# A causal attention and FP4 feed-forward layer on eight cores: the residual split moved to TensorE and ScalarE, quantisation in eight VectorE steps, a transposed output projection, six runs in place of eight

## The chip, the cores and the metric

The kernel runs on the 8 cores of one Trainium2 chip, every core doing one eighth of the rows and no core talking to another. The time of an execution is device time in microseconds (us) of the slowest core. A profiled execution has that time too, and beside it the span of each core from its first to its last instruction. Engines are named as in the profile: PE is TensorE (PEld its weight loads), DVE is VectorE, ACT is ScalarE, POOL is GpSimd, SP is SyncE, which issues most transfers.

## What is computed

One layer for 2048 tokens of 128 values, in float32:

```
x = x + attention(layernorm(x))     # 16 heads of 8, causal, exact row maximum subtracted, Wo behind it
x = x + ffn(layernorm(x))           # gate and up 128 -> 352, silu(gate) * up, down 352 -> 128

def fp4_quant_dequant(x):           # on the input and the weight of all three products of the ffn
    xb = x in blocks of 16
    scale = max(max(|xb|) / 6, 1e-12)
    xn = xb / scale
    idx = searchsorted([0.25, 0.75, 1.25, 1.75, 2.5, 3.5, 5.0], |xn|)
    return [0, 0.5, 1, 1.5, 2, 3, 4, 6][idx] * sign(xn) * scale
```

The grid of eight values decides what a rounding error costs, so attention is computed with more than bf16 precision: q and k are split into three bf16 parts each.

## The kernel before

Core c owns the 256 query rows c, c+8, c+16, ..., as two segments of 128 rows, and reads all 2048 keys in four chunks of 512. All instructions of an engine stand in one list, in an order that a planner in the file works out when the program is built: `make_orders` plays the steps of `all_steps` on six clocks (one for each engine and one for transfers), with the durations of `stages`, the dependences of `needs`, a priority for each step (`rank`) and a patience for each engine (`PATIENCE`). Each engine then executes its list strictly in order, waiting on semaphores. Seven of the eight PSUM banks are handed out by the same planner; the eighth holds the running sum of the products with V.

- **Front.** For the own rows ("q") and each key chunk (0 to 3): load `x_q` or `x_sb`, statistics (`stats`, `mean_var`) on DVE, `rstd` on POOL, `xn` on DVE, transposes to `xn_T`, projection by PE into a bank. Then the split into three bf16 parts `parts`: part 1 is a cast of the projection, `qk_rest` is the projection less part 1 (step `rest_1`), part 2 a cast of that, part 3 the rest less part 2. Casts are on ACT, subtractions on DVE (`SPLIT_ON_VEC`: q, 0, 1, 2) or POOL (chunk 3). Six transfers of 128 KB for each block ("spreads") then lay the parts out head by head in `QP` and `KP`, from two queues (SP's and POOL's). All loads of x and the feed-forward weights are issued in the first 4 us, chunk 1 from ACT's queue.
- **Scores and maxima.** A unit is one quad of heads (four) times one range of query groups of 32 rows. PE computes its scores bank by bank (512 columns, L1159) and adds the causal mask by a product with `strip_mask` (L1164). DVE reduces each bank to a maximum per row (`part_max`, L1024), and a unit to `neg_max` (L1031). POOL splits it into bf16 parts (L895 to L901), PE writes them into a row of `QP` (`max_T`, L1235, copied by ACT at L982).
- **Probabilities.** A run is a quad and a range of groups. For each key tile of 128, PE computes the transposed scores less the maximum (`prob`, L1180), ACT takes the exponential (`probs`, L932), POOL clears what lies above the diagonal (L851), and PE multiplies with V in float32 (`pv`, L1207, nine columns a head: eight values and a column of ones). The sum of a run goes to `acc_sb` (`acc`, L938).
- **Output of attention.** PE transposes `acc_sb` back to rows (`out_T`, L1240); DVE adds 1e-8 to the denominators, inverts them and multiplies (`den`, `rden`, `attn`, L1071 to L1077, 4 denominators a row and quad); once all quads of a segment are there, PE transposes `attn` (L1244), ACT copies it, PE multiplies with Wo (L1247), DVE adds x.
- **Feed-forward.** For each segment: statistics, `f_rstd` on POOL, `fx` (L1095), quantisation of x in two halves (jobs ("x", segment, half)), transpose, gate and up products (L1260), tanh on ACT, silu times up on DVE (`th`, `hg`), quantisation of h in two halves, transpose (L1267), down product (L1275), sum with x (`y_sb`), store. The weights are quantised on the chip too: two jobs `w` and one `wd`.
- **Quantisation.** `quantise` has nine steps: block maximum, scale, its reciprocal, scaled value, then the power of two of the value by masking its exponent bits, maximum with 1 and product with 1.5 x 2^22, add, subtract, product with the scale. Step 8 of the `w` jobs and steps 6 to 8 of the `h` jobs of segment 0 are on POOL, all others on DVE.
- **Warming products.** Where the planner leaves PE idle before, between or after work, it puts products of `ident_b` with itself (L1129), whose result nobody reads.

The runs before, and the order of the units in them:

```
RUNS = [(0, 2, 3), (0, 2, 2), (0, 4, 1), (0, 4, 0), (2, 8, 2), (2, 8, 3), (4, 8, 0), (4, 8, 1)]   # first group, last group, quad
```

## Time and profile before

| | |
|---|---|
| median of 3 runs | 110.99 us (110.61 to 112.05) |
| the profiled execution | 111.48 us |
| its span, slowest core (core 6) | 109.7 us |
| spans of the eight cores | 107.5 to 109.7 us |
| busy, share of the span: PE, DVE, ACT, POOL | 89%, 83%, 64%, 46% |
| chain of waits, share: DVE, PE, transfers | 49%, 35%, 7% |
| granted PE clock, by core | 0.984 to 1.0 of 2.4 GHz |

The span starts at the first instruction; what lies around it in the profiled execution is 1.8 us. Times in the views are us from the start of the span. A busy PE is not PE at its peak: matmuls are pipelined, so the duration of one is longer than the step from one to the next. The step is what counts, and it is read from the start times. The same holds, by 0.1 us or so, for DVE and ACT.

### The profile page before, as it was taken

Reading aid. Unit: us, or ns where it says so; the run is one execution under the profiler, and the core shown is the slowest. Engines: PE = TensorE matmul, PEld = TensorE weight load, DVE = VectorE, ACT = ScalarE, POOL = GpSimd, SP = SyncE. Lnnn points to the kernel's source line nnn. Section 1 sums busy time; section 2 is a strip of 40 time slices with the busy share of each in tenths; the row PEclk is TensorE's granted clock in tenths of the full one; section 3 lists DMA queues with packets and bytes.
Section 4 is the critical chain, followed back from the end, with each engine's and each line's share of the span. In section 5 each row is a group of like instructions: output and inputs, shape, how many; then the busy total and the mean of one; then the engine's idle time right before and its main releaser. Section 6 shows DMA issues by size and latency. Waiting matters only on the chain.

```text
span 109.7 us, 5480 instructions; the slowest of 8 cores (107.5 to 109.7 us)
## 1 busy us (share of the span) xinstructions
PE 97.3 (89%) x2315; PEld 76.3 (70%) x2315; DVE 91.2 (83%) x284; ACT 70.1 (64%) x160; POOL 50.9 (46%) x162
## 2 busy tenths in 40 slices
PE   2969999989978998699999999979899797929997
PEld 2958777757657774576776667868668565919896
DVE  4838999698999999999999999999957706994941
ACT  3970347937846967299998798969898773002220
POOL 7553659736968644501561144616662250209000
PEclk9999999999999999999999999999999999999999
DMA  1986085898630200000000000000000000000000
GB/s 22 256 254 197 3 215 160 254 269 215 182 106 0 54 9 6 0 6 0 6 0 6 6 0 6 6 6 6 6 0 6 6 0 0 6 0 0 6 24 24
DMA packets 4823, 6.38 MB, mean 58 GB/s; under 512 B 640, under 2 KB 3712, under 8 KB 4800
## 3 DMA queue, kind: packets, MB, share of 16 engines
q1 hardware_dynamic: 4032, 4.21, 14.1%
q0 software_dynamic: 480, 1.31, 4.2%
q10 hardware_dynamic: 288, 0.52, 2.0%
q8 instruction: 18, 0.29, 1.1%
q14 instruction: 5, 0.04, 0.1%
HBM read 1.98 MB, written 0.13 MB: 19 GB/s over the span
## 4 chain that ended last, share of the span: by engine, by line
DVE 49%; PE 35%; DMA 7%; issue 3%; ACT 3%; POOL 1%; SPq 0%; ACTq 0%
DVE part_max L1024 37%; DMA x_sb<-x_keys 7%; PE ps L1129 6%; PE ps L1207 5%; PE ps L1180 5%; PE ps L1226 4%; PE ps L1230 3%; PE ps L1260 2%; PE ps L1275 2%; DVE stats L1042 2%; PE ps L1220 1%; PE ps L1159 1%; DVE neg_max L1031 1%; ACT probs L932 1%; DVE xn L1052 1%
## 5 line engine op out<-in xcount | busy, mean ns | idle before, releaser
L932 ACT ACTIVATE probs<-ps 128x384 f32<-128x384 f32 (+6 forms) x104 | 42.8, 453 | 8.6 <-PE ps L1180 6.2
L1024 DVE TENSOR_REDUCE part_max<-ps 128x1 f32<-128x512 f32 (+2 forms) x74 | 44.2, 669 | 0.4 <-PE ps L1159 0.4
L1180 PE MATMUL ps<-QP,KP 128*32 128x256 bf16 (+11 forms) x704 | 34.8, 249 | 1.0 <-issue 0.7
L1159 PE MATMUL ps<-KP,QP 128*32 128x512 bf16 (+1 forms) x320 | 28.6, 360 | 1.1 <-DVE part_max L1024 0.6
L1207 PE MATMUL ps<-probs,V 128*9 128x128 f32 (+11 forms) x704 | 27.9, 248 | 0.6 <-POOL probs L851 0.6
L851 POOL TENSOR_SCALAR_AFFINE_SELECT probs<-probs 128x64 f32<-128x64 f32 (+1 forms) x72 | 18.6, 270 | 18.2 <-ACT probs L932 17.0
L1180 PEld LDWEIGHTS ps<-QP,KP 128*32 128x32 bf16 x704 | 18.6, 96 | 7.0 <-DVE part_max L1024 1.8
L1129 PE MATMUL ps<-ident_b 128*128 128x128 bf16 x298 | 20.7, 230 | 2.0 <-POOL ident_b L838 2.0
L1129 PEld LDWEIGHTS ps<-ident_b 128*128 128x128 bf16 x298 | 19.6, 104 | 2.7 <-POOL ident_b L838 2.0
L1207 PEld LDWEIGHTS ps<-probs,V 128*9 128x9 f32 x704 | 16.0, 90 | 3.7 <-POOL probs L851 0.9
L1159 PEld LDWEIGHTS ps<-KP,QP 128*32 128x32 bf16 x320 | 9.8, 95 | 4.3 <-DVE part_max L1024 1.2
L1164 PE MATMUL ps<-strip_mask,ident_b 128*32 128x256 bf16 x128 | 8.9, 272 | 0.0
L982 ACT CAST QP<-ps 3x512 bf16<-3x512 f32 (+1 forms) x10 | 4.9, 494 | 3.2 <-PE ps L1235 3.0
L895 POOL CAST neg_parts<-neg_max 128x4 bf16<-128x4 f32 (+1 forms) x10 | 2.3, 226 | 9.2 <-DVE neg_max L1031 9.2
L1226 PE MATMUL ps<-xn_T,wa 128*128 128x512 f32 (+1 forms) x10 | 5.1, 596 | 0.2
L1235 PE MATMUL ps<-ident_b,neg_parts 128*3 128x128 bf16 x32 | 3.4, 218 | 2.0 <-DVE part_max L1024 1.7
L860 POOL TENSOR_TENSOR rstd<-var_eps,minus_half 128x4 f32<-128x4 f32 (+1 forms) x5 | 5.0, 1002 | 0.4
L946 ACT CAST parts<-qk_rest 128x512 bf16<-128x512 f32 x5 | 3.1, 618 | 3.3 <-DVE qk_rest L719 2.3
L1230 PEld LDWEIGHTS ps<-wa,xn_T 128*128 128x128 f32 x32 | 4.2, 193 | 1.4 <-issue 1.4
L882 POOL DMA_DIRECT2D KP<-parts x8 | 4.5, 561 | 0.6 <-ACT parts L952 0.6
L1220 PE MATMUL ps<-ident,xn 128*128 128x128 f32 x18 | 3.6, 297 | 1.1 <-DVE xn L1052 1.1
L1052 DVE TENSOR_SCALAR xn<-x_sb,mean_var,rstd 128x128 f32<-128x128 f32 x16 | 4.5, 351 | 0.1
(106 smaller groups left out, 128.7 us busy)
## 6 DMA issues: line engine op xcount, KB each, us to landing
KP<-parts SPq DMA_DIRECT2D x16, 128.0 KB, 2.8
KP<-parts POOLq DMA_DIRECT2D x8, 128.0 KB, 2.9
x_sb<-x_keys SPq DMA_DIRECT2D x3, 256.0 KB, 7.7
QP<-parts SPq DMA_DIRECT2D x4, 128.0 KB, 2.6
wgu_in<-w_gate_up SPq DMA_DIRECT2D x1, 352.0 KB, 7.2
wa<-w_attn ACTq DMA_DIRECT2D x1, 256.5 KB, 4.4
x_sb<-x_keys ACTq DMA_DIRECT2D x1, 256.0 KB, 7.5
QP<-parts POOLq DMA_DIRECT2D x2, 128.0 KB, 2.8
```

Source lines behind the costliest of these rows:

```text
L851: nc.gpsimd.affine_select(out=newest, in_=newest, compare_op=ALU.is_ge, fill=0.0, base=CORES - 1, pattern=[[0, heads], [CORES, SUB]], chan ...
L860: nc.gpsimd.tensor_tensor(rstd[:, k, 0:t], var_eps[:, k, 0:t], minus_half[:, 0:t], ALU.pow).then_inc(rstd_done, 1)
L932: nc.scalar.activation(probs[:, i % P_RING, 0:n], ps[:, bank_of[step], 0:n], ACT.Exp).then_inc(prob_done, 1)
L1024: ins = nc.vector.tensor_reduce(maxima[:, slots[0]:slots[-1] + 1:slots[-1] - slots[0] or 1], pieces, AX_X, ALU.max)
L1052: nc.vector.tensor_scalar(xn[:, n, t], tokens[:, t], mean_var[:, n, t, 0:1], rstd[:, n, t:t + 1], ALU.subtract, ALU.mult).then_inc(xn_done, 1)
L1129: pe.matmul(ps[:, ACC_BANK, OWN:OWN + P], ident_b[:], ident_b[:], start=True, stop=True, skip_group_check=True)
L1159: mm = pe.matmul(ps[GROUP * h:GROUP * (h + 1), slot, col:col + w], QP[:, 2 * g + k, head, GROUP * r:GROUP * (r + 1)], KP[:, 2 * g + k, k0: ...
L1164: mm = pe.matmul(ps[GROUP * h:GROUP * (h + 1), slot, col - STRIP:col], ident_b[:, 0:GROUP], strip_mask[:], start=False, stop=True, skip_gr ...
L1180: mm = pe.matmul(tile[c:c + GROUP, k * w:(k + 1) * w], KP[:, pair, kt * P + c:kt * P + c + GROUP], QP[:, pair, :, subs.start * SUB:subs.st ...
L1207: mm = pe.matmul(ps[rows:rows + DH + 1, ACC_BANK, end - n:end], V1[:, kt, g * QUAD + h, :], probs[:, i % P_RING, h % heads * n:(h % heads ...
L1226: mm = pe.matmul(bank[:, 0:w], wq if a[0] == "q" else wk, xn_T[:, n, 0:w], start=True, stop=True)
L1230: mm = pe.matmul(bank[:, t * P:(t + 1) * P], xn_T[:, n, t * P:(t + 1) * P], wv, start=True, stop=True)
```

## The change

- **Runs.** Eight become six; the two quads that were cut at group 2 now each have one run over all eight groups. The scores to be reduced are the same; they now fill 72 banks of 512 columns where there were 70 of 512 and 4 of 256. Masks of two half banks are added by one product of 512 columns.
- **Split.** `qk_rest` is gone. The projection stays in its PSUM bank; a cast makes part 1, PE subtracts it in the bank by a product with `minus_ident_b`, the next cast makes part 2, PE subtracts that, the third cast makes part 3. Seven of the fifteen casts are on DVE (`CASTS_ON_VEC`), eight on ACT. The scale of q moves into the weights (`wq_heads`).
- **Layer norm.** `xn` of chunks 0, 1 and 3 moves from DVE to ACT (`NORM_ON_ACT`), with a small DVE step `norm_bias` ahead of it.
- **Loads.** Chunks 1, 2 and 3 are issued by SP once chunk 0 has landed; the feed-forward weights behind the spreads of chunk 3, and behind them a new array `wo_in` (Wo padded to the layout of `acc_sb`).
- **Output of attention.** No transposes: 1e-8 is added as a bias of the copy to `acc_sb`; a product with `den_rows` puts each head's denominator in all of its rows; DVE inverts 128 or 256 columns out of PSUM (`rden`) and multiplies (`attn`, which is transposed already); four products with `wo_in` accumulate in one bank, three of them (`proj_0`) ahead of the last run.
- **Quantisation.** Eight steps, all on DVE. The masking pair (and, or) gives 1.5 x 2^22 times the power of two directly; the maximum joins the addition and the subtraction. For x, `f_rstd` enters with the scale, so that `fx` no longer waits for it.
- **Planner.** The priority is now the length of the way to the end plus a small bias; scores may hold five banks and probabilities two (before: three and one); durations and latencies in its tables are changed. The order of all lists is therefore new.

```diff
-EXPONENT = 0x7F800000
+TWO_OR_FOUR = 0x40800000
+TO_ROUND_BASE = 0x0B400000
-Q_STEPS = 9
+Q_STEPS = 8
-RUNS = [(0, 2, 3), (0, 2, 2), (0, 4, 1), (0, 4, 0), (2, 8, 2), (2, 8, 3), (4, 8, 0), (4, 8, 1)]
+RUNS = [(0, 4, 1), (0, 4, 2), (0, 8, 0), (0, 8, 3), (4, 8, 1), (4, 8, 2)]
-SPLIT_ON_VEC = ("q", 0, 1, 2)
-WEIGHTS_BEHIND = len(UNITS) - 1
-POOL_JOBS = {"w": (8,), "wd": (), "x": (), "h": (6, 7, 8)}
-ACT_LOADS = (1,)
+CASTS_ON_VEC = (("q", 0), ("q", 2), (0, 0), (1, 0), (1, 2), (2, 0), (3, 1))
+NORM_ON_ACT = (0, 1, 3)
+WEIGHTS_BEHIND = len(UNITS) - 3
+POOL_JOBS = {"w": (), "wd": (), "x": (), "h": (), "last h": ()}
-BANK_SHARE = {"score": 3, "prob": 1}
+BANK_SHARE = {"score": 5, "prob": 2}
...
+        def cast(eng, copy, step):
+            kind, b = step
+            part = ("proj", "part_2", "part_3").index(kind)
+            if kind == "proj":
+                eng.wait_ge(shared_filled, filled(step))
+            else:
+                eng.wait_ge(rest_filled, rest_no[step] + 1)
+            copy(parts[:, block_no(b), part], ps[:, bank_of["proj", b]]).then_inc(cast_done[kind][cast_engine(b, part)], 1)
...
             elif i == 1:
-                ins = unit.tensor_scalar(scale, amax, 1.0 / 6.0, 1e-12, ALU.mult, ALU.max)
+                sixth = f_rstd[:, job[1]:job[1] + 1] if of_x else 1.0 / 6.0
+                ins = unit.tensor_scalar(scale, amax, sixth, 1e-12, ALU.mult, ALU.max)
...
             elif i == 4:
-                ins = unit.tensor_scalar(m.bitcast(I32), a.bitcast(I32), EXPONENT, None, ALU.bitwise_and)
+                ins = unit.tensor_scalar(m.bitcast(I32), a.bitcast(I32), TWO_OR_FOUR, TO_ROUND_BASE, ALU.bitwise_and, ALU.bitwise_or)
             elif i == 5:
-                ins = unit.tensor_scalar(m, m, 1.0, ROUND_BASE, ALU.max, ALU.mult)
+                ins = unit.scalar_tensor_tensor(out=a, in0=m, scalar=ROUND_BASE, in1=a, op0=ALU.max, op1=ALU.add)
             elif i == 6:
-                ins = unit.tensor_tensor(a, a, m, ALU.add)
-            elif i == 7:
-                ins = unit.tensor_tensor(a, a, m, ALU.subtract)
+                ins = unit.scalar_tensor_tensor(out=a, in0=m, scalar=ROUND_BASE, in1=a, op0=ALU.max, op1=ALU.subtract)
...
                 elif kind == "load":
                     c = a[0]
+                    if c > 0:
+                        sp.wait_ge(x_loaded[0], 16)
                     sp.dma_start(x_sb[:, c], x_keys[c]).then_inc(x_loaded[c], 16)
...
+                elif kind == "ln_norm":
+                    act.wait_ge(bias_done, bias_no["ln_bias", b] + 1)
+                    for t in range(block_tiles(b)):
+                        nc.scalar.activation(xn[:, n, t], tokens[:, t], ACT.Identity, scale=rstd[:, n, t:t + 1],
+                                             bias=norm_bias[:, n, t:t + 1]).then_inc(xn_done["act"], 1)
...
+                elif kind in ("part_2", "part_3"):
+                    wait_cast(pe, b, part)
+                    pe.matmul(ps[:, bank_of["proj", b]], minus_ident_b[:], parts[:, block_no(b), part], start=False, stop=True,
+                              skip_group_check=True).then_inc(rest_filled, 1)
...
-                    nc.vector.tensor_scalar(den[:, run, 0:n], heads[:, :, :, DH], DEN_EPS, None, ALU.add).then_inc(den_done, 1)
-                    nc.vector.reciprocal(rden[:, run, 0:n], den[:, run, 0:n]).then_inc(rden_done, 1)
+                    nc.vector.reciprocal(rden[:, g, cols], ps[:, bank_of[step], 0:n]).then_inc(rden_done, 1)
+                    nc.vector.tensor_tensor(attn[:, g, cols], acc_sb[:, g, cols], rden[:, g, cols],
+                                            ALU.mult).then_inc(shared_drained["vec"], 1)
...
                 elif kind == "f_norm":
-                    vec.wait_ge(f_rstd_done, m + 1)
-                    nc.vector.tensor_scalar(fx[:, m], x1[:, m], f_mean_var[:, m, 0:1], f_rstd[:, m:m + 1],
+                    vec.wait_ge(f_means_done, m + 1)
+                    nc.vector.tensor_scalar(fx[:, m], x1[:, m], f_mean_var[:, m, 0:1], 1.0 / 6.0,
                                             ALU.subtract, ALU.mult).then_inc(f_norm_done, 1)
...
+                    elif kind == "norm_out":
+                        mm = pe.matmul(bank[:, 0:len(segs) * P], den_rows[:], acc_sb[:, g, segs[0] * P:(segs[-1] + 1) * P],
+                                       start=True, stop=True)
+                    elif kind in ("proj_0", "out_proj"):
+                        for run in runs_done:
+                            wait_drained(pe, ("norm_out", run))
+                            mm = pe.matmul(bank[:, 0:D], attn[:, g, m * P:(m + 1) * P], wo_in[:, g],
+                                           start=(run == runs_of(m)[0]), stop=(kind == "out_proj"), skip_group_check=True)
```

Three places where the lists move. Line numbers are those of the kernel that is listed, so that L1024 of before and L1040 of the changed one are the same statement.

DVE between the last but one `neg_max` and the quantisation of `wd`, before: the reductions of the last unit stand in one piece, and both `w` jobs behind them.

```order
L1031 TENSOR_REDUCE neg_max<-part_max 128x4
L1024 TENSOR_REDUCE part_max<-ps 128x1 x12
L1024 TENSOR_REDUCE part_max<-ps 128x2
L1031 TENSOR_REDUCE neg_max<-part_max 128x4
L772 TENSOR_REDUCE q_scale<-wgu_in 128x22 x2
L774 TENSOR_SCALAR q_scale<-q_scale 128x22 x2
```

The same place now, the last unit and what follows:

```order
L1047 TENSOR_REDUCE neg_max<-part_max 128x4
L798 SCALAR_TENSOR_TENSOR q_a<-q_m,q_a 128x352 x2
L1040 TENSOR_REDUCE part_max<-ps 128x1 x2
L800 SCALAR_TENSOR_TENSOR q_a<-q_m,q_a 128x352
L1040 TENSOR_REDUCE part_max<-ps 128x1 x2
L800 SCALAR_TENSOR_TENSOR q_a<-q_m,q_a 128x352
L1040 TENSOR_REDUCE part_max<-ps 128x1 x2
L802 TENSOR_TENSOR wgu_in<-q_a,q_scale 128x352
L1040 TENSOR_REDUCE part_max<-ps 128x1 x6
L802 TENSOR_TENSOR wgu_in<-q_a,q_scale 128x352
L1040 TENSOR_REDUCE part_max<-ps 128x2
L1047 TENSOR_REDUCE neg_max<-part_max 128x4
```

The sixteen steps of the two `w` jobs have moved in among the reductions of the last two units; behind the last `neg_max` stand only the `wd` job and, new, the four inversions of 256 and 128 columns.

PE behind the last `max_T` (the products `ident_b,neg_parts`), before: most of two runs of probabilities is still to come, and the transposes of `acc_sb`.

```order
L1235 MATMUL ps<-ident_b,neg_parts 3x128 x4
L1180 MATMUL ps<-QP,KP 32x256 x8
L1207 MATMUL ps<-probs,V 9x48 x4
L1207 MATMUL ps<-probs,V 9x32 x4
L1207 MATMUL ps<-probs,V 9x16 x4
L1240 MATMUL ps<-ident,acc_sb 128x128 x5
L1180 MATMUL ps<-QP,KP 32x256 x8
L1207 MATMUL ps<-probs,V 9x128 x4
L1180 MATMUL ps<-QP,KP 32x256 x8
L1207 MATMUL ps<-probs,V 9x128 x8
```

The same place now:

```order
L1267 MATMUL ps<-ident_b,neg_parts 3x128 x4
L1223 MATMUL ps<-probs,V 9x128 x16
L1196 MATMUL ps<-QP,KP 32x64 x8
L1223 MATMUL ps<-probs,V 9x128 x4
L1196 MATMUL ps<-QP,KP 32x32 x8
L1196 MATMUL ps<-QP,KP 32x256 x24
L1223 MATMUL ps<-probs,V 9x128 x8
```

One run has only its last products left there, and one whole run follows. From there to the last product with V, the widths of the groups of eight of L1180 (now L1196) add up to 5888 columns before and 3296 now, those of the groups of four of L1207 (now L1223) to 3296 and 3072.

DVE at the very end, before: both halves of the last segment interleaved, nothing of the first segment behind them.

```order
L790 TENSOR_TENSOR hg<-q_a,q_scale 128x176
L788 TENSOR_TENSOR q_a<-q_a,q_m 128x176
L1115 TENSOR_TENSOR y_sb<-ps,x 128x128
L790 TENSOR_TENSOR hg<-q_a,q_scale 128x176
L1115 TENSOR_TENSOR y_sb<-ps,x 128x128
```

And now: the second segment's h is quantised, and behind it the last five instructions of the first segment's.

```order
L800 SCALAR_TENSOR_TENSOR q_a<-q_m,q_a 128x176 x2
L802 TENSOR_TENSOR hg<-q_a,q_scale 128x176 x2
L798 SCALAR_TENSOR_TENSOR q_a<-q_m,q_a 128x176
L800 SCALAR_TENSOR_TENSOR q_a<-q_m,q_a 128x176 x2
L802 TENSOR_TENSOR hg<-q_a,q_scale 128x176 x2
L1130 TENSOR_TENSOR y_sb<-ps,x 128x128 x2
```

PE accordingly transposes and multiplies the second segment first and the first one last, four L1306 and four L1314 each.

## Rows read from the trace of the kernel before

**Rows 1.** The page: GB/s moved, in 40 slices of 2.74 us.

```profile
GB/s 22 256 254 197 3 215 160 254 269 215 182 106 0 54 9 6 0 6 0 6 0 6 6 0 6 6 6 6 6 0 6 6 0 0 6 0 0 6 24 24
```

**Rows 2.** The chain that ended last: start us, duration us, what.

```profile
1.25 7.30 DMA x_sb<-x_keys
...
62.37 7.79 DVE part_max L1024 x13
...
71.56 0.22 PE ps L1235
...
89.79 0.49 PE ps L1207 x24
```

**Rows 3.** Transfers: issuing queue, count, KB each, median us from issue to landing.

```profile
KP<-parts SPq DMA_DIRECT2D x16, 128.0 KB, 2.8
...
x_sb<-x_keys SPq DMA_DIRECT2D x3, 256.0 KB, 7.7
...
x_q<-x_own SPq DMA_DIRECT2D x1, 128.0 KB, 4.2
```

**Rows 4.** Timeline of DVE, front: start us, us, line, operation, out<-in, count.

```profile
8.57 0.87 DVE L1042 BATCH_NORM_STATS2 stats<-x_sb 128x6 f32<-128x128 f32 x4 [0.92 <-DMA x_sb<-x_keys]
...
11.52 1.12 DVE L1052 TENSOR_SCALAR xn<-x_sb,mean_var,rstd 128x128 f32<-128x128 f32 x4
...
18.75 0.69 DVE L728 TENSOR_TENSOR parts<-qk_rest,parts 128x512 bf16<-128x512 f32 x1
```

**Rows 5.** Timeline of PE, front: the first scores.

```profile
22.55 0.40 PE L1159 MATMUL ps<-KP,QP 128*32 128x512 bf16 x4 [0.34 <-DMA KP<-parts]
```

**Rows 6.** Timeline of DVE around the quantisation of the weights.

```profile
70.27 0.94 DVE L772 TENSOR_REDUCE q_scale<-wgu_in 128x22 f32<-128x352 f32 x2
...
73.06 0.59 DVE L784 TENSOR_SCALAR q_m<-q_m 128x352 f32<-128x352 f32 x2
73.56 0.95 DVE L786 TENSOR_TENSOR q_a<-q_a,q_m 128x352 f32<-128x352 f32 x2
...
75.30 0.51 DVE L772 TENSOR_REDUCE q_scale<-wd_in 128x22 f32<-128x352 f32 x1
```

**Rows 7.** Groups by form: the inversions (busy us, mean ns of one).

```profile
L776 DVE RECIPROCAL q_scale<-q_scale 128x11 f32<-128x11 f32 x4 | 0.8, 218 | 0.0
...
L776 DVE RECIPROCAL q_scale<-q_scale 128x22 f32<-128x22 f32 x3 | 0.7, 261 | 0.0
...
L776 DVE RECIPROCAL q_scale<-q_scale 128x4 f32<-128x4 f32 x4 | 0.6, 178 | 0.0
```

**Rows 8.** Busy us and instructions (x) of each engine in three stretches.

```profile
core 6: us, PE busy (x) PEld busy (x) DVE busy (x) ACT busy (x) POOL busy (x), PEclk, DMA share, GB/s
22.55:44.80 22.25, 19.45 (x583) 13.80 (x584) 21.65 (x44) 14.66 (x39) 13.99 (x52) 1.00 0.36 96
44.80:71.56 26.76, 26.51 (x799) 19.21 (x800) 26.55 (x53) 23.23 (x56) 10.17 (x49) 1.00 0.01 4
71.56:90.29 18.73, 16.78 (x548) 13.16 (x548) 13.06 (x57) 15.79 (x39) 8.27 (x22) 1.00 0.02 4
```

**Rows 9.** Timeline of PE, behind the last `max_T` and at the end.

```profile
75.13 0.39 PE L1180 MATMUL ps<-QP,KP 128*32 128x256 bf16 x8
75.35 0.39 PE L1207 MATMUL ps<-probs,V 128*9 128x128 f32 x8
...
102.16 1.13 PE L1275 MATMUL ps<-wd_T,hq_T 88*128 88x128 f32 x8
```

**Rows 10.** Timeline of DVE, the end.

```profile
93.32 0.29 DVE L1085 TENSOR_TENSOR x<-ps,x_q 128x128 f32<-128x128 f32 x1
...
104.23 0.34 DVE L786 TENSOR_TENSOR q_a<-q_a,q_m 128x176 f32<-128x176 f32 x1
104.48 0.34 DVE L790 TENSOR_TENSOR hg<-q_a,q_scale 128x176 f32<-128x176 f32 x1
...
107.45 0.29 DVE L1115 TENSOR_TENSOR y_sb<-ps,x 128x128 f32<-128x128 f32 x1 [1.93 <-PE ps L1275]
```

More of the change, by code:

```diff
@@ L151, in segs_done, with runs_of @@
     return [s for s in range(SEGS) if lo < GROUPS * (s + 1) <= hi]
[L154 to L155 removed]
+def runs_of(m):
+    return [i for i in range(len(RUNS)) if m in segs_done(i)]
 def units_of(run):
@@ L318, in needs @@
         if i > 0:
-            return after("quant", job, i - 1, extra=SAME_ENGINE)
+            return after("quant", job, i - 1, extra=SAME_ENGINE) + (after("f_rstd", job[1]) if job[0] == "x" and i == 1 else [])
         if job[0] in "xh":
```

449 lines of the change are left out of this document (230 added, 219 removed).

## The prediction

> **What bounds the kernel now.** I read the slices, the chain of waits, the timelines of DVE and PE, then busy time by stretch. The span of 109.7 us falls into four stretches, each with its own limit. *Front*, to 22.6 us: the first link of the chain is the load of chunk 0, issued at 1.25 and landed at 8.55 [rows 2]; statistics, norm, projection, split and spreads follow, and the first score starts at 22.55 [rows 5]. *Maxima*, to the last `max_T` at 71.56: DVE reduces without a break, 13 banks in 7.79 us, 0.60 us each [rows 2]. PE is full as well: from 44.8 to 71.56 it is busy 26.51 of 26.76 us [rows 8]. Its columns can be counted: a group of eight L1180 of 256 columns takes 0.22 us, as does a group of L1207 of 128 [rows 9], and a bank of scores of 512 takes 0.22. Counted so, the lists hold 25.5 us of columns in those 26.8 us, a ratio of 1.05. *Last runs*, 71.56 to 90.28, where the last product with V ends [rows 2]: 18.7 us for 13.6 us of columns, ratio 1.37; ACT is busy 15.8 of them with exponentials [rows 8]. *End*: a serial chain through DVE until `y_sb` starts at 107.45 [rows 10], then the store, to 109.7.
>
> **The change, front.** Only `x_q`, chunk 0 and the attention weights (577 KB) are in flight first. The slices show 255 GB/s from about 2.7 us on [rows 1], so 577 KB are through at 5.0; I take 5.3 for chunk 0, 3.2 us earlier. Chunks 1 to 3 are issued at 5.4 to 6.7. The first bytes come 1.7 us or so after an issue and 768 KB take 3.0 us, so that all have landed by 10.2 if they share the rate. Before, chunk 0 landed 7.3 us after its issue though it was nearly first, and the median of the three on SP's queue is 7.7 [rows 2, 3]: they share. I take 9.7 for chunk 1. The Trainium skill ("DMA: Bandwidth & Descriptors", Queues, rings and completion order) says that each DMA engine consumes its descriptors in ring order; by that, chunk 1 would be there at about 8.7 and the sum 1 us lower. The trace speaks for sharing, so the sum goes by it.
>
> Then I walk the new lists, in which DVE waits in order. Statistics of chunk 0 end at 7.7 (0.87 us and the aggregation, 1.25 in all [rows 4]); those of chunk 1 end at 10.9; the first cast of q behind them at 11.5; PE's subtraction of it stands ahead of the projection of chunk 0, which so ends at 13.1; casts of chunk 0: DVE to 13.8, ACT to 15.9 (behind a subtraction on PE and the copy of chunk 1), ACT to 17.5 (behind two copies of V). Before, part 3 was ready at 19.4 [rows 4] and the scores began 3.1 us later; the spreads keep their 2.8 us [rows 3], so the first score starts at 20.6, **2 us earlier**. DVE's own list reaches its first reduction at 20.95 (the third cast of chunk 1 is ahead of it). Norms on ACT give DVE 3 x 1.12 us back [rows 4]; the casts cost what the subtractions did, 0.6 us each.
>
> **Maxima.** From 20.95: 72 reductions x 0.60 = 43.1; seven `neg_max` ahead of the last reduction 1.2; one cast 0.6; and now both `w` jobs. Their steps without the last took 5.03 us behind the last maximum [rows 6]. The step that goes is the cheap one: two L784 are 0.50 us from start to start, but the masking pair leaves two steps of two inputs at 0.87 a pair, as L786 [rows 6], so seven steps cost 4.5 and the product on DVE that POOL did 0.9: 5.4. With 0.5 for stalls the last reduction ends at 71.75 and the last `max_T` starts 1.4 later, as before: **73.15**, 1.6 us later than before. DVE gains nothing here; what it gained in front goes into the quantisation. PE must have done 46.1 us of columns by then, against 42.5; from the fourth `max_T` (28 reductions and four `neg_max` on, about 40.1) they are 30.4 in 33.0 us, a ratio of 1.08. That is above the 1.05 shown, so DVE stays the limit, narrowly.
>
> **Last runs.** This is where the gain is. Behind the last `max_T` PE has 10.7 us of columns and not 13.6 (3296 for 5888 in L1180, 3072 for 3296 in L1207, 2.6 for 2.8 of the rest), and ACT, in proportion to the widths of L1180, 9 us of work for 15.8. Two probability banks let PE and ACT overlap. At 1.15 times the columns, with the wait for the last masks included, it is 12.5 us: the last product with V ends at **85.65**, 4.6 us earlier. Bounds: 11.3 (ratio 1.05) and 14.7 (ratio 1.37).
>
> DVE's cover there: `wd_in` is behind four inversions. The trace has no inversion of 128 columns. From 4 to 22 columns one grows from 178 to 261 ns [rows 7], 4.6 ns a column, and from 11 to 22 3.9; I take 4.1, so 0.7 us for 128 and 1.2 for 256. The low end is one column a cycle as in a reduction, 0.3 us; the high end doubles the slope. At 4.1 DVE has `wd` ready at 81.0 and PE asks for it at 81.4; the x job of segment 0 is done at 85.5, and the last inversion is wanted at 86.7. Both fit by less than 1.5 us. The Trainium skill ("VectorE: DVE Perf Modes", the 8-slice pipeline walkthrough) tells that the reciprocal runs an iterative divide with a repeat count of 8. Read as eight cycles a column it would double the slope; the rows show half of it, and I go by them.
>
> **End**, from 85.65. Accumulator, `norm_out`, inversion, product and one product with `wo_in` replace inversion of 4, two transposes and two copies: x of segment 1 starts 2.6 us after the last product with V, and 3.0 before [rows 10]. Then DVE, in order: statistics, `fx`, maxima 1.55; silu of segment 0 1.25; seven steps of x 1.7; the first steps of h of segment 0 2.1; silu of segment 1 1.25; its h 3.35; the five instructions left of segment 0 1.25 (0.25 each from start to start [rows 10]). That is 15.05 us, where h was ready at 15.2 before: the step saved is spent on what POOL did. And then segment 0 has to pass PE behind segment 1's down product (1.13 us for both halves [rows 9]), so that `y_sb` starts 18.0 us after the last product with V, against 17.2. **The end gets 0.9 us longer**: 103.7, and 2.25 for the sum and the store: span 105.95.
>
> **Sum**: the last `max_T` 1.6 later (the front's gain is in that), last runs 6.2 shorter, end 0.9 longer: span 109.7 - 3.75 = 105.95, with the 1.8 us around it 107.7 for the profiled execution of 111.5. That one stands 0.5 above the median of the runs, so **107.3**.
>
> **Rivals.**
> - *As summed*, 107.3, own range 105.8 to 108.9: 0.52.
> - *Chunk 1 lands in ring order, or inversions at 0.3 us*: 1 to 1.7 us less, 105.9. The landings before speak against the first, the slope of [rows 7] against the second. This is the page's rule on rings worked out here. 0.12.
> - *Loads land as late as before*, 7.7 us after issue [rows 3]: chunk 1 at 13.4, DVE stands before its statistics, everything 3.6 later: 110.9. Against it: before, four chunks and the weights were in flight. 0.10.
> - *Inversions at twice the slope*: 3.7 us more on DVE before the last one (two of 256, three of 128), less the 1.2 of slack, and 0.5 in the chain: 110.3. 0.08.
> - *PE becomes the bound between the maxima*. Probability banks are now whole (two heads of up to 256), scores may hold five of seven, and PE needs 1.08. At 1.21, its mean from 22.55 to 90.28 (67.7 us for 56.1), the last `max_T` is 3.8 later: 111.1. 0.11. Should it run as from 22.55 to 44.8, 22.25 us for 17.0, ratio 1.31, it is 6.8 later: **114.1, slower than before**; that begins at 1.22 and is 2% slower from 1.28. Against it: the 1.31 was at the front, with projections still to come and DVE ahead of PE. 0.05.
> - *The change does nothing* where it counts, because the six runs leave the same columns: excluded by the lists. Other losses: 0.02.
>
> **Numbers.** 107.3; the range takes in the inversions, both ends of the last runs and the middle rivals: 104.7 to 111.2. A difference of 2% is about what runs of this kernel can tell from none: faster is below 108.8, slower above 113.2. Faster: nearly all of the first case, the second and a bit of the others, 0.64; same 0.30; slower 0.06.
>
> **What would show it.** Chunk 0 landing near 5.3 and chunk 1 near 9.7; the first L1174 at 20.6 and the first L1040 near 21; no idle DVE ahead of L1040 after that; the last L1267 at 73; the last L1223 12.5 us later; L1092 of 128 columns at 0.7 us; last L1130 18 us behind the last L1223. I am wrong if DVE idles between maxima (PE's columns are the bound), or if the last runs take 15 us or more, because then the wait for exponentials, not the column count, sets them.

## The result: 5% slower, where 3% faster was forecast

| | before | after |
|---|---|---|
| median (range) of the runs taken side by side | 111.41 us (110.61 to 112.05) | 117.23 us (116.14 to 118.24) |
| ratio of the runs side by side, 95% interval | | 1.049 (1.036 to 1.062) |
| profiled execution, span of the slowest core | 111.5, 109.7 | 118.24, 116.4 |

Forecast were 107.3 us (0.967 of the 110.99 of before) and a range of 104.7 to 111.2. The ratio here and below leaves out executions in which one die ran disturbed, and the profiled execution of after (1.0 us above its median) is one of those; both holes shown below stand in undisturbed executions of the experiments too.

First the page of after: busy time and three of its rows of 40 slices (2.9 us each; PEclk is the granted clock of TensorE in tenths), then the chain that ended last.

```profile
span 116.4 us, 5155 instructions; the slowest of 8 cores (113.7 to 116.4 us)
...
PE 102.5 (88%) x2166; PEld 80.1 (69%) x2166; DVE 94.3 (81%) x259; ACT 69.0 (59%) x155; POOL 46.7 (40%) x159
...
PE   2999999899996699999999999964999951499999
...
DVE  5868694499999699999999999999919669959510
...
PEclk9999999999999999999999999999589999558999
...
PE 49%; DVE 39%; POOL 4%; issue 4%; ACT 3%; POOLq 0%; DVEq 0%
```

Two holes in PE's row, each with a fall of the granted clock behind it: at 77 to 80 us, and at 96 to 101. The kernel before had a mean clock of 1.000 on its slowest core, and 6.7 us less of span. Numbers are of the slowest core (core 4) where no other is named.

**Hole 1, behind the last `max_T`.** DVE there (start, duration, operation):

```profile
74.49 0.51 DVE L784 TENSOR_REDUCE q_scale<-wd_in 128x22 f32<-128x352 f32 x1
74.92 1.75 DVE L1092 RECIPROCAL rden<-ps 128x256 f32<-128x256 f32 x1
76.70 0.42 DVE L1094 TENSOR_TENSOR attn<-acc_sb,rden 128x256 f32<-128x256 f32 x1
77.04 0.95 DVE L1092 RECIPROCAL rden<-ps 128x128 f32<-128x128 f32 x1
...
78.23 0.95 DVE L1092 RECIPROCAL rden<-ps 128x128 f32<-128x128 f32 x1
...
79.43 1.75 DVE L1092 RECIPROCAL rden<-ps 128x256 f32<-128x256 f32 x1
...
81.55 0.17 DVE L787 TENSOR_SCALAR q_scale<-q_scale 128x22 f32<-128x22 f32 x1
```

And PE's waits from 75 to 97 us (total, times, longest):

```profile
PE ps L1196 <- DVE attn L1094: 2.6, 3, 1.1
```

Four `norm_out` products fill four of the seven shared banks one right behind the other. DVE needs 6.6 us, to 81.55, to invert and free them, and PE wants those same banks for the next scores of probabilities: it stands three times, 2.6 us in all. The windows (stretch, length, busy time of PE, PEld, DVE, ACT and POOL, granted clock, DMA share, GB/s) show the price of standing:

```profile
78.00:80.00 2.00, 0.57 (x22) 0.50 (x26) 1.94 (x4) 0.22 (x1) 0.33 (x2) 1.00 0.00 0
80.00:82.00 2.00, 1.24 (x44) 0.92 (x36) 1.93 (x4) 1.57 (x3) 0.00 (x0) 0.94 0.04 8
82.00:84.00 2.00, 2.00 (x48) 1.64 (x41) 1.86 (x5) 1.21 (x3) 0.00 (x0) 0.50 0.00 0
84.00:86.00 2.00, 2.00 (x81) 1.82 (x73) 0.63 (x2) 1.58 (x4) 0.00 (x0) 0.71 0.03 8
```

PE was busy for 0.57 of 2 us; then the clock is 0.50, the 1.2 GHz level, just when there is work again. The last product with V ends at 92.27, 16.5 us behind the last `max_T` (75.79, the first of its four products, as in the kernel before); 12.5 were forecast, 18.7 it was before [rows 8]. Over the eight cores it is 15.7 to 16.5 us, and it was 17.3 to 18.7.

**Hole 2, at the end.** PE from `gate_up` of segment 0 on:

```profile
95.08 1.36 PE L1299 MATMUL ps<-wgu_T,fxq_T 128*128 128x176 f32 x8
100.11 0.45 PE L1290 MATMUL ps<-ident,fx 128*128 128x128 f32 x1 [3.67 <-DVE fx L802]
101.00 2.69 PE L1299 MATMUL ps<-wgu_T,fxq_T 128*128 128x176 f32 x8 [0.45 <-ACT fxq_T L1004]
103.48 6.23 PE L1144 MATMUL ps<-ident_b 128*128 128x128 bf16 x90
109.55 0.60 PE L1306 MATMUL ps<-ident,hg 128*88 128x128 f32 x4
```

The same eight L1299 take 1.36 us and then 2.69, at a clock of 0.50. The 90 idle products L1144 behind them are slowed as well: they end at 109.5, and `h_T` of segment 1, whose input was ready at about 108, stands behind them. The kernel before had 51 such products in the gap in front of `f_T`; here there are none. The plan did put 25 idle steps there, but steps of the kind "start", which emit nothing once the first values were used. The last `y_sb` starts 21.3 us behind the last product with V (20.5 to 21.3 over the cores): 18.0 were forecast, 17.2 it was before [rows 10].

The 10.4 us between the forecast span (105.95) and this one (116.4) are: first reduction 1.3 later, maxima 1.3 longer, last runs 4.0, end 3.3, store 0.6. The 1.3 of the maxima belong to this core alone: on the other seven the stretch from the first reduction to the end of the last takes 50.9 to 51.1 us.

### The profile page after: what moved, and what is told of

Same layout as the page of the kernel before. It is cut to its first block, busy times and chain, and to the rows that moved or that the text cites. A ratio compares the mean times of both kernels' runs of the same rounds, so it can differ in the third digit from the quotient of the medians.

```text
span 116.4 us, 5155 instructions; the slowest of 8 cores (113.7 to 116.4 us)
## 1 busy us (share of the span) xinstructions
PE 102.5 (88%) x2166; PEld 80.1 (69%) x2166; DVE 94.3 (81%) x259; ACT 69.0 (59%) x155; POOL 46.7 (40%) x159
## 4 chain that ended last, share of the span: by engine, by line
PE 49%; DVE 39%; POOL 4%; issue 4%; ACT 3%; POOLq 0%; DVEq 0%
DVE part_max L1040 22%; PE ps L1144 15%; PE ps L1196 8%; PE ps L1223 7%; PE ps L1174 5%; DVE rden L1092 5%; PE ps L1299 2%; PE ps L1285 2%; PE ps L1314 2%; DVE parts L716 2%; DVE attn L1094 2%; POOL KP L905 1%; ACT xn L961 1%; PE ps L1180 1%; ACT probs L953 1%
## 5 line engine op out<-in xcount | busy, mean ns | idle before, releaser
L1040 DVE TENSOR_REDUCE part_max<-ps 128x1 f32<-128x512 f32 (+1 forms) x72 | 44.9, 683 | 2.7 <-PE ps L1180 1.7
L953 ACT ACTIVATE probs<-ps 128x512 f32<-128x512 f32 (+9 forms) x96 | 38.2, 482 | 10.6 <-PE ps L1196 7.8
L1196 PE MATMUL ps<-QP,KP 128*32 128x256 bf16 (+15 forms) x640 | 31.4, 266 | 4.7 <-DVE attn L1094 2.6
L1223 PE MATMUL ps<-probs,V 128*9 128x128 f32 (+15 forms) x640 | 27.6, 264 | 0.1
L1196 PEld LDWEIGHTS ps<-QP,KP 128*32 128x32 bf16 x640 | 18.2, 99 | 11.1 <-issue 4.0
L1144 PE MATMUL ps<-ident_b 128*128 128x128 bf16 x283 | 21.1, 240 | 2.2 <-POOL ident_b L854 2.2
L1144 PEld LDWEIGHTS ps<-ident_b 128*128 128x128 bf16 x283 | 19.8, 110 | 3.4 <-POOL ident_b L854 2.2
L1223 PEld LDWEIGHTS ps<-probs,V 128*9 128x9 f32 x640 | 17.1, 94 | 3.0 <-ACT acc_sb L968 0.7
L999 ACT CAST QP<-ps 3x512 bf16<-3x512 f32 x8 | 4.6, 578 | 7.8 <-PE ps L1267 7.6
L1092 DVE RECIPROCAL rden<-ps 128x128 f32<-128x128 f32 (+1 forms) x6 | 7.3, 1217 | 1.4 <-PE ps L1274 1.4
L1180 PE MATMUL ps<-strip_mask,ident_b 128*32 128x256 bf16 (+1 forms) x96 | 8.2, 308 | 0.0
L716 ACT CAST parts<-ps 128x512 bf16<-128x512 f32 x8 | 4.7, 587 | 2.1 <-PE ps L1232 1.8
L716 DVE CAST parts<-ps 128x512 bf16<-128x512 f32 x7 | 4.6, 680 | 1.3 <-PE ps L1256 1.3
L961 ACT ACTIVATE xn<-x_sb,norm_bias,rstd 128x128 f32<-128x128 f32 x12 | 4.9, 482 | 0.5 <-DVE norm_bias L1074 0.5
```

The lines of the kernel that those rows point to most:

```text
L716: copy(parts[:, block_no(b), part], ps[:, bank_of["proj", b]]).then_inc(cast_done[kind][cast_engine(b, part)], 1)
L953: nc.scalar.activation(probs[:, i % P_RING, 0:n], ps[:, bank_of[step], 0:n], ACT.Exp).then_inc(prob_done, 1)
L961: nc.scalar.activation(xn[:, n, t], tokens[:, t], ACT.Identity, scale=rstd[:, n, t:t + 1], bias=norm_bias[:, n, t:t + 1]).then_inc(xn_done ...
L1040: ins = nc.vector.tensor_reduce(maxima[:, slots[0]:slots[-1] + 1:slots[-1] - slots[0] or 1], pieces, AX_X, ALU.max)
L1092: nc.vector.reciprocal(rden[:, g, cols], ps[:, bank_of[step], 0:n]).then_inc(rden_done, 1)
L1144: pe.matmul(ps[:, ACC_BANK, OWN:OWN + P], ident_b[:], ident_b[:], start=True, stop=True, skip_group_check=True)
```

## Experiments

The theory: the two holes are 7.3 of these 10.4 us, and neither is work that the change computes. The rivals: the exponentials on ACT, or DVE's time itself, set the last runs; DVE's own chain sets the end. The experiments ran in three groups, each on one chip beside the kernel before. Ratios are to the kernel before, which had 111.8, 111.2 and 111.6 us in the three groups; kernels are compared by their ratios. "The stretch" is the time from the start of the last `max_T` to the end of the last product with V, "the tail" that from there to the start of the last `y_sb`, both on the slowest core. A line number can be two lower in a kernel whose edit takes lines out.

### Idle products in the gap

```diff
-WARM_STEPS = [... (("start", 64), ("x", 26), ("h", 26)) ...]
+WARM_STEPS = [... (("start", 29), ("x", 21), ("h", 26)) ...]
```

> The changed kernel with 29 instead of 64 idle products allowed at the start and 21 instead of 26 behind out_proj; nothing but the L1144 products moves: 63 stand between gate_up of segment 0 and f_T of segment 1, 78 (for 90) ahead of h_T, none at the very end. In the changed kernel PE is idle there from 96.44 to 100.11, the granted clock falls to 0.50 from 100 to 104, the eight L1299 of segment 1 take 2.69 us and the 90 products 6.23 us, ending 1.5 us after h of segment 1 is there. Theory (the empty gap costs the clock, and the slow clock costs the end): the clock stays at 1.00, L1299 takes 1.4 us, the products end before h, last y_sb 18.5 to 19 us after the last product with V in place of 21.3, the kernel 2.3 to 3.0 us faster than the change, about 114.5. Rival (the end is set by DVE's own chain, the products are cover only): last y_sb stays 21 us behind, time within 0.5 us of the change.

Measured: 113.48 us, ratio 1.015 (1.009 to 1.022) for 1.049, which is 3.8 us; 2.3 to 3.0 were expected. PE at the end:

```profile
95.77 3.68 PE L1144 MATMUL ps<-ident_b 128*128 128x128 bf16 x63
99.61 0.30 PE L1290 MATMUL ps<-ident,fx 128*128 128x128 f32 x1 [0.16 <-DVE fx L802]
100.36 1.43 PE L1299 MATMUL ps<-wgu_T,fxq_T 128*128 128x176 f32 x8 [0.45 <-ACT fxq_T L1004]
101.62 4.52 PE L1144 MATMUL ps<-ident_b 128*128 128x128 bf16 x78
106.09 0.65 PE L1306 MATMUL ps<-ident,hg 128*88 128x128 f32 x4
```

The eight L1299 are back at 1.43 us, and the last `y_sb` starts 18.3 us behind the last product with V (91.78 to 110.06), close to the 18.0 of the forecast. Hole 1 is as it was: the waits for `attn` are 2.6 us again and the stretch 16.1 us (75.67 to 91.77).

Two cores of this execution tell the wait and the clock apart. Core 5, in two windows:

```profile
76.00:78.00 2.00, 0.34 (x14) 0.12 (x8) 1.93 (x5) 0.46 (x2) 0.72 (x3) 1.00 0.00 0
...
80.00:82.00 2.00, 1.83 (x80) 1.79 (x84) 1.86 (x6) 1.54 (x4) 0.00 (x0) 1.00 0.00 0
```

On cores 5 and 7 the waits for `attn` are the same 2.5 and 2.6 us and the clock stays at 1.00 throughout: the stretch is 14.8 us. On the other six the clock falls to 0.50 and it is 15.5 to 16.5. Against the 11.5 us of the next two kernels, some 3.3 us of hole 1 are the banks, and 0.7 to 1.7 the clock.

### A copy for the inversion, and the true cost in the planner

```diff
-  nc.vector.reciprocal(rden[:, g, cols], ps[:, bank_of[step], 0:n])
+  nc.vector.tensor_copy(rden[:, g, cols], ps[:, bank_of[step], 0:n])
```

> The changed kernel with a copy in place of the six inversions L1092 (the output projection is then not divided by its denominators); all orders as in the changed kernel. There an inversion takes 0.95 us (128 columns) or 1.75 us (256), four norm_out hold four of seven banks while DVE works through 6.6 us, PE stands 2.6 us behind attn, and the granted clock falls to 0.50 from 82 to 84. Theory (the inversions' length is the cause of the late last product with V): a copy takes 0.2 to 0.4 us, the waits for attn go, the clock stays up, last max_T to last product with V 16.5 us falls to 12.5 to 13.5, the last inversion on the path gives 0.7 more, 4 to 5 us faster than the change, about 112.5. Rival A (exponentials on ACT set that stretch): it stays at 15 us or more, and the kernel gains 0.7 to 1.5 us. Rival B (the wait moves to w_T or wd_T): a new wait of over 1 us for the quantised weights.

The second leaves the inversions as they are and changes a number of the planner:

```diff
-        return ("pe", 0.05 + 0.22 * n), ("vec", 0.2 + 0.22 * n)
+        return ("pe", 0.05 + 0.22 * n), ("vec", (1.2, 2.2)[n - 1])
```

> The changed kernel with the planner's DVE cost of norm_out raised from 0.42 and 0.64 us to 1.2 and 2.2 us, near what inversion and product take in the trace; the same instructions, with other banks and another order behind the last max_T. Theory (the banks that norm_out holds, not DVE's time, starve PE): the waits for attn on PE go, the last product with V is 1.5 to 3 us earlier, and as much off the time, about 115. Rival (DVE's 6.6 us themselves set the stretch, because w_T and wd_T wait for the quantised weights behind them): the wait goes over to L1319 or L1330 and the time stays within 0.7 us.

Measured: 112.83 us (ratio 1.010, 1.005 to 1.016) and 112.89 us (1.010, 1.007 to 1.014): alike, 4.3 us under the change; for the second 1.5 to 3 were expected. The stretch is 11.5 us (76.21 to 87.73) and 11.6 (74.85 to 86.45), and in neither does PE wait for `attn` ahead of L1196. The second is the telling one, because DVE inverts there as long as ever. Its DVE, and its windows over the place of the hole:

```profile
73.98 1.75 DVE L1092 RECIPROCAL rden<-ps 128x256 f32<-128x256 f32 x1
...
79.43 0.95 DVE L1092 RECIPROCAL rden<-ps 128x128 f32<-128x128 f32 x1
```

```profile
76.00:78.00 2.00, 2.00 (x94) 1.99 (x87) 1.97 (x3) 2.00 (x7) 0.95 (x4) 1.00 0.03 8
78.00:80.00 2.00, 1.59 (x76) 1.32 (x64) 1.97 (x4) 2.00 (x5) 0.00 (x0) 1.00 0.00 0
80.00:82.00 2.00, 2.00 (x43) 1.82 (x43) 1.86 (x6) 2.00 (x6) 0.37 (x2) 1.00 0.04 8
```

DVE is full with inversions from 74 to 80.6, PE and ACT are all but full beside it, and the clock stays at 1.00. With the true cost the planner gives the probabilities banks that are free at that time: in the lists of the change the next three tiles of probabilities behind the last `max_T` take three of the four banks of `norm_out`; here the first two take other banks and the third the one that DVE frees first. So it was the banks that `norm_out` held, and not the length of the inversions by itself, that starved PE. The rival of the second, that `w_T` or `wd_T` would take the wait over, did not happen, but it was not tested cleanly: with the true cost the planner also moved `wd_T` out of the stretch. It stood ahead of the last products with V in the change (88.20) and stands behind them here:

```profile
90.06 0.60 PE L1330 MATMUL ps<-ident,wd_in 128*88 128x128 f32 x4
```

DVE, whose own order changed with it, ends `wd_in` only at 88.5 here, 2 us behind the last product with V. What `wd_T` would have cost at its old place with the inversions at full length, no run shows. The exponentials don't set the stretch: ACT is busy 9.2 of the 12 us from 74 to 86. Hole 2 is still in both kernels (a tail of 20.6 and 22.0 us).

### Both

> The planner's true cost of norm_out together with the idle products of the first of these runs. If both theories hold and their gains add: 4 to 5.5 us faster than the change, 112 to 113.5, still not faster than the kernel before by 2%. If they overlap (one clock drop behind both): no more than the larger one.

Measured: 110.36 us, ratio 0.980 (0.974 to 0.987). In hundredths of the ratio the gains alone were 3.4 and 3.9, together they are 6.9 (7.7 us), more than the 4 to 5.5 us expected and nearly their sum; the row PEclk has a 9 in all 40 slices. The stretch is 11.7 us (76.69 to 88.38), the tail 18.5.

### The copy once more, with the banks right

The edit of the copy on top of the last kernel.

> The kernel with both corrections (e4_both) and a copy in place of the six inversions (the output projection is not divided by its denominators). With the planner's old cost the copy brought the last product with V 11.4 us behind the last max_T; the true cost with full inversions brought the same 11.4 to 11.5. Theory (the banks were the harm, the length of an inversion is hidden once they are right, but for the last): the stretch stays at 11.2 to 11.6 us; only the last inversion, 0.96 us against 0.2, lies on the path, and the kernel is 0.6 to 1.0 us faster than e4_both. Rival (DVE's time behind the last maximum is the limit as well): w_T and wd_T come earlier and 2 us or more are gained.

(The kernel leaves the division out.) Measured: 109.17 us, ratio 0.984 (0.978 to 0.989), not to be told from 0.980: the 0.6 to 1.0 us expected don't show in the time, and the 2 us or more of the rival are excluded. In the traces (slowest core) the stretch is 11.4 us for 11.7 and the tail 18.1 for 18.5; `x` of segment 1 starts 3.5 us behind the last product with V, and 3.8 with inversions. So the inversions themselves, with the banks right, cost about 0.7 us there, and are little of the loss.

### Where the loads' time comes from

These are the kernel with both corrections, with the order of the loads changed and nothing else. In the first all chunks of x are issued one behind the other:

```diff
                     c = a[0]
-                    if c > 0:
-                        sp.wait_ge(x_loaded[0], 16)
                     sp.dma_start(x_sb[:, c], x_keys[c]).then_inc(x_loaded[c], 16)
```

> e4_both without the wait of chunks 1 to 3 for chunk 0: all loads are issued one behind the other, every order as in e4_both. There chunk 0 is in by 6.1 us and the first score starts at 21.7. Theory (the loads share the rate, so the wait brings chunk 0 forward): chunk 0 lands at 8 us or later, as in the kernel before, the first score starts 1.5 to 2 us later, DVE ends its maxima 1 to 2 us later, time 1 to 2 us more, about 112. Rival (the spreads, which now land 4 us behind their issue, limit the front): the first score moves by under 0.7 us and the time by under 0.5.

Measured: 109.52 us, ratio 0.986 (0.982 to 0.991); the first score at 21.73, where it was 21.67. Three more chunks in flight cost chunk 0 nothing that matters: over the eight cores it lands 3.3 to 4.7 us after its issue, and 3.3 to 4.9 with the wait. The wait, which the change added and on which the forecast built its 3.2 us, does nothing. Two more runs ask what then made chunk 0 late in the kernel before. The first also issues the feed-forward weights straight behind chunk 3, the second then moves chunk 1 to ACT's queue:

```diff
     if kind == "load_wf" and eng == "sp":
-        return [need for r, _ in spreads(CHUNKS - 1) for need in after("spread", CHUNKS - 1, r)]
+        return after("load", CHUNKS - 1, by="sp")
```

> f2_loads_together with the loads of w_gate_up, w_down and w_out issued straight behind chunk 3, as the kernel before did with the first two, and not behind the last spread. In f2_loads_together chunk 0 is in before 6.08 us although three more chunks are in flight; in the kernel before it landed 7.3 us after its issue. Theory S (what is in flight shares the rate, and the weights were what made chunk 0 late): the first landing of x_sb goes from 4.2 to over 6 us after its issue, statistics of chunk 0 start at 7.5 or later, first score 1.5 us later. Theory Q (one queue serves its loads in their order; chunk 0 was late because chunk 1 came over ACT's queue beside it): the first landing stays at 4.2 to 4.8, the first score at 21.7 plus or minus 0.3, time within 0.5 us.

```diff
-                    sp.dma_start(x_sb[:, c], x_keys[c]).then_inc(x_loaded[c], 16)
+                    if c != 1:
+                        sp.dma_start(x_sb[:, c], x_keys[c]).then_inc(x_loaded[c], 16)
...
                     act.dma_start(wa[:], w_attn).then_inc(w_loaded, 16)
+                    act.dma_start(x_sb[:, 1], x_keys[1]).then_inc(x_loaded[1], 16)
```

> The same with chunk 1 issued on ACT's queue behind the attention weights, as in the kernel before. Theory Q: chunk 0 now lands later than in h1_weights_in_front, 6 us or more after its issue, and chunk 1 about as early as chunk 0. Theory S: no difference to h1_weights_in_front beyond 0.5 us, as the same bytes are in flight.

The time from issue to landing of the four chunks, and DVE's first statistics of one, in the first of these kernels:

```profile
DMA to landing us min/median/max: 3.4/5.5/6.2
```

```profile
6.08 0.87 DVE L1056 BATCH_NORM_STATS2 stats<-x_sb 128x6 f32<-128x128 f32 x4
```

And in the second:

```profile
DMA to landing us min/median/max: 6.3/6.5/6.6
```

```profile
7.53 0.87 DVE L1058 BATCH_NORM_STATS2 stats<-x_sb 128x6 f32<-128x128 f32 x4 [1.36 <-DMA x_sb<-x_keys]
```

With 784 KB of weights issued behind them, the first chunk lands as early as ever, 3.4 us after its issue, and the four chunks and three weights land in the order in which they were issued (4.7, 7.1, 7.8, 8.9, 9.8, 11.1, 11.8 us). With one chunk moved to ACT's queue each takes 6.3 to 6.6 us, and DVE waits 1.36 us: theory Q. Over the eight cores chunk 0 takes 3.4 to 4.7 us in the first kernel, 4.3 to 6.3 in the second and 5.8 to 7.3 in the kernel before. So here loads of one queue came one after the other, and chunk 0 was late where a load of another queue ran beside it. The Trainium skill ("DMA: Bandwidth & Descriptors", Queues, rings and completion order) says that a DMA engine consumes its descriptors in ring order; the trace agrees for one queue, 3.4 us for the first chunk with everything behind it.

Times: 108.82 us, ratio 0.975 (0.968 to 0.981), and 109.46, ratio 0.980 (0.973 to 0.987). The second starts its first score 0.7 us later (22.58 for 21.89).

The first of the two is the fastest kernel of the study, 2.5% under the kernel before. Against `f2_loads_together` the intervals of the ratios, on two chips, just part (0.981 and 0.982). In the traces of the two only 0.3 us lies between the medians of the eight spans (106.5 and 106.8 us); why its order of loads should be the better one stays open.

### The parts of the change by themselves

Two kernels are the one before with a single part of the change.

```diff
-Q_STEPS = 9
+Q_STEPS = 8
-POOL_JOBS = {"w": (8,), "wd": (), "x": (), "h": (6, 7, 8)}
+POOL_JOBS = {"w": (), "wd": (), "x": (), "h": ()}
...
-                ins = unit.tensor_scalar(m.bitcast(I32), a.bitcast(I32), EXPONENT, None, ALU.bitwise_and)
+                ins = unit.tensor_scalar(m.bitcast(I32), a.bitcast(I32), TWO_OR_FOUR, TO_ROUND_BASE, ALU.bitwise_and, ALU.bitwise_or)
...
```

> The kernel before with the quantisation in eight steps, all on DVE, alone (masking pair, two steps of two inputs; nine steps and POOL's share go); eight runs, loads and output projection as before. By the sum of the prediction DVE gets 0.9 us for the product of a w job and 0.5 us less for the step left out, and at the end saves two steps of h and x but does three of POOL's: time within 1 us of the kernel before, if anything up to 1.0 us slower. Rival (DVE is so tight between the maxima and the end that POOL's share decides): 2 us slower or more.

Measured: 111.57 us, ratio 1.003 (1.000 to 1.006). By itself the quantisation is worth nothing either way, as the sum had it.

```diff
-RUNS = [(0, 2, 3), (0, 2, 2), (0, 4, 1), (0, 4, 0), (2, 8, 2), (2, 8, 3), (4, 8, 0), (4, 8, 1)]
+RUNS = [(0, 4, 1), (0, 4, 2), (0, 8, 0), (0, 8, 3), (4, 8, 1), (4, 8, 2)]
```

> The kernel before with the six runs alone; its planner with ranks, one bank for probabilities and three for scores orders them. The columns behind the last max_T fall from 13.6 us. If the six runs carry the gain of the last stretch, the last product with V comes under 16 us behind the last max_T in place of 18.7 and the time falls by 1.5 to 3 us. Rival (one probability bank makes PE and ACT take turns on each tile of 512, and DVE waits for scores between the maxima): the maxima end 2 us or more later and the time rises by 1 to 4 us. The chance of the second is the larger.

Measured: 111.68 us, ratio 1.005 (1.001 to 1.009); the stretch is 19.4 us (70.91 to 90.28). Neither expectation came: six runs gain nothing in the old plan, and lose at most 1%. The lists say why. Behind the last `max_T` the widths of the probability products (L1180) add up to 6496 columns, where they were 5888 before and are 3296 in the change, and those with V to 3648 for 3296 and 3072: in the old plan the six runs leave more there, not less. The other way round, the corrected kernel with the eight runs of before:

> e4_both with the eight runs of the kernel before and all else of the change. The six runs did nothing in the kernel before (its last product with V stayed at 90.3 us). Theory (the six runs shorten the last stretch only with two probability banks): 13.6 us of columns instead of 10.7 behind the last max_T, last product with V 14 to 15 us behind it instead of 11.5, time 2 to 3.5 us above e4_both, about 113. Rival (the two banks alone were the gain): 11.5 to 12.5 us and within 1 us of e4_both.

Measured: 112.77 us, ratio 1.010 (1.002 to 1.018). The stretch is 10.9 us (78.86 to 89.72), so the theory that the six runs shorten it falls; eight runs have it as short. Its premise of 13.6 us of columns was wrong: the new planner leaves the eight runs the same 3296 columns behind the last `max_T`, and 2944 with V. The expected time (2 to 3.5 us above `e4_both`; 3.3 by the ratios) came, but for another reason. It is lost in front: the first score starts at 25.44 and not at 21.67, because the new planner, given eight runs, puts the projections of chunk 3 to keys and values ahead of it. What makes the last stretch short is then what is left of the change: the planner's new order, by the longest way to the end, the larger shares of banks, and the output without transposes. These were not tried apart in a run.

### No idle products at all

```diff
-WARM_STEPS = [... (("start", 29), ("x", 21), ("h", 26)) ...]
+WARM_STEPS = [... (("start", 29), ("x", 0), ("h", 0)) ...]
```

> f2_loads_together without the 63 and the 78 idle products between gate_up of segment 0 and h_T. If an idle PE costs the granted clock and the clock costs the end: it falls to 0.50 behind out_proj, L1299 of segment 1 takes 2.7 us instead of 1.4, h_T, their copies' wait and the down products run at half clock, the last y_sb 2 to 3 us later than the 18.1 us behind the last product with V, 111.5 to 112.5. Rival (the products only hold the clock up for work that DVE's chain hides): less than 0.7 us.

Measured: 113.05 us, ratio 1.012 (1.004 to 1.021), against 0.986 for `f2_loads_together`, from which it differs in this alone, and 0.975 for `h1_weights_in_front` on the same chip. Its windows:

```profile
90.00:92.00 2.00, 1.31 (x9) 0.79 (x7) 1.86 (x7) 0.87 (x3) 0.00 (x0) 1.00 0.00 0
92.00:94.00 2.00, 0.00 (x0) 0.00 (x0) 1.90 (x11) 0.18 (x1) 1.13 (x3) 0.85 0.00 0
...
96.00:98.00 2.00, 1.55 (x6) 1.52 (x6) 1.51 (x8) 0.27 (x1) 0.00 (x0) 0.50 0.00 0
...
106.00:108.00 2.00, 2.00 (x12) 1.97 (x10) 0.29 (x1) 0.74 (x2) 0.00 (x0) 0.50 0.04 8
```

```profile
95.62 0.45 PE L1288 MATMUL ps<-ident,fx 128*128 128x128 f32 x1 [4.06 <-DVE fx L802]
96.51 2.69 PE L1297 MATMUL ps<-wgu_T,fxq_T 128*128 128x176 f32 x8 [0.45 <-ACT fxq_T L1002]
```

PE idles, the clock falls, and it does not come back before the end. The eight products of `gate_up` take 2.69 us, and the tail is 22.0 us (87.34 to 109.30) for 18.1; over the cores 21.7 to 22.0 for 18.1 to 18.5. So the idle products are worth 3.2 to 3.9 us of the tail, and 2.9 us of the time by the ratios to `f2_loads_together`.

## Why the prediction was wrong, step by step

- *Loads.* Chunk 0 landed at 5.63 (forecast 5.3), in time for DVE at 6.07, and chunk 1 at 9.16 (9.7). The times held and their reason did not: "they share" was read off landings before [rows 3] in which two queues had run side by side. The ring rule, given 0.12 as a rival, was the right one for one queue; the 1 us that it was to gain on chunk 1 did not come, as DVE was not ready for chunk 1 before 9.25.
- *First score.* Forecast 20.6, measured 21.70. The last part of chunk 0 was cast at 17.50, as walked (17.5). Two things failed. "The spreads keep their 2.8 us" did not hold: the one that follows this cast was issued at 17.53 and landed at 21.31, 3.8 us later (2.9 to 4.3 over the cores), where its like before took 2.7 (19.47 to 22.20). And PE's own list was not walked to its first score: the products that stand ahead of it end at 21.35, later than the forecast, spread or no spread. PE waits the last 0.36 us for the spread here; on five of the eight cores it doesn't wait at all, and its first score starts at 21.29 to 21.85, straight behind those products. So the spread has little of the 1.1 us and PE's list the rest. PE's last steps before its first score, then the DMA issues of after, KB and median us to landing:

```profile
20.97 0.38 PE L1232 MATMUL ps<-parts,minus_ident_b 128*128 128x512 bf16 x1
21.70 0.40 PE L1174 MATMUL ps<-KP,QP 128*32 128x512 bf16 x4 [0.36 <-DMA KP<-parts]
```

```profile
KP<-parts SPq DMA_DIRECT2D x14, 128.0 KB, 4.3
KP<-parts POOLq DMA_DIRECT2D x10, 128.0 KB, 3.9
```

- *Maxima.* A reduction costs 0.60 and the `w` steps what was said; 50.8 us were forecast from the first to the end of the last, 52.1 measured on the slowest core, of which 0.9 is DVE idle at 39.4 behind a PE that waited 1.9 us for nothing that the profile shows. On its other seven cores the stretch took 50.9 to 51.1. This step held; PE did not become the bound.
- *Last runs.* The columns were right: once nothing starves PE the stretch takes 11.3 to 12.0 us, over all cores of the kernels with both corrections, between the low bound given (11.3) and the 12.5 forecast; `wd_T`, 0.6 us, stands outside it there. The step that failed is the sentence on DVE's cover, "both fit by less than 1.5 us". It was checked against when PE needs `wd` and x, and not against the banks that a waiting `norm_out` holds. The inversions were also mis-sized: 0.95 and 1.75 us, not 0.7 and 1.2; a column costs 6.2 ns from 128 to 256, where 4.1 was taken from the slopes from 4 to 22 columns [rows 7]. The Trainium skill ("VectorE: DVE Perf Modes", the 8-slice pipeline walkthrough) gives the reciprocal a repeat count of 8, which the prediction read as twice the slope, 8.2; the trace lies between the two. The rival built on it (110.3, 0.08) priced the longer inversions and not what they hold.
- *End.* 18.0 us against 21.3: the term is nearly right (18.1 to 18.5 in the kernels with both corrections and six runs, though `x` of segment 1 came 3.0 us behind the last product with V and not 2.6), and what failed is an unwritten step, that PE's idle products stay where they were. They stood in the lists that were read. No gap of PE was walked for what would keep the clock up, and no rival had the clock in it.
- *Signs.* The one rival on the slower side (PE the bound between the maxima) did not happen. The last runs did take more than the 15 us that were named as a sign of being wrong, but not for the reason given with it: PE waited for banks, and the stretch fell to 11.6 us with the same exponentials.
- *What is left.* With both holes closed the kernels have 0.975 to 0.986 of the kernel before, where 107.3 would be 0.967. In `h1_weights_in_front` the span is 107.1 us for the 105.95 forecast: the first reduction 1.5 later, the maxima 0.1 longer, the last runs 0.6 shorter, the end 0.1 longer. The miss that remains is that of the first score, where PE's list was not walked (21.89 there, with the spread landed at 21.16).

## What to carry to other kernels

A product whose result waits in a shared PSUM bank costs the bank for as long as its reader takes; where a planner's cost for that reader is too low, the list it writes makes others wait for the bank, and TensorE can pay twice, in the wait (3.3 us here) and in the clock behind it (up to 1.7). Walk the list of every engine to an event, and not only the transfer that it waits for. After each change to an order, walk TensorE's gaps and see what fills each one; padding that depends on a condition can vanish without a trace in the plan. Before a wait is put in front of a load, see which queue the other loads are on. Before a stretch's gain is put down to one part of a change, count what the lists hold there with that part alone.
